# Spacing the first gathers of a mixture-of-experts loop: five at once, then two each behind the weights of tiles 3 and 4

**Trace summary.** One profiled execution on the slowest core, in us unless ns is written; L12 is line 12 of the kernel. 1 busy time (PEld: TensorE's weight loads), 2 busy tenths in 40 slices (PEclk: granted clock), 3 DMA queues, 4 the chain that ended last, 5 costly groups with the idle time before them and its releaser, 6 DMA issues.

```text
span 417.2 us, 8465 instructions
## 1 busy us (share of the span) xinstructions
PE 370.9 (89%) x2962; PEld 337.4 (81%) x2962; DVE 310.3 (74%) x475; ACT 262.2 (63%) x508; POOL 260.9 (63%) x190
## 2 busy tenths in 40 slices
PE   8389999995898988999999899999998388998996
PEld 8278999995664477899998789999898377998996
DVE  4745544552799699999999999999978854454662
ACT  3315433340497999999999999999736415243431
POOL 7055667653001009999999999999970044766754
PEclk9689999999799999999999999999999789999999
DMA  6926621111930269544454444444327231111110
GB/s 216 338 57 188 173 55 48 43 33 33 355 148 4 50 151 22 167 144 127 129 157 157 127 127 152 160 133 127 115 97 308 62 68 34 46 41 46 40 40 32
DMA packets 42730, 47.47 MB, mean 114 GB/s; under 512 B 13313, under 2 KB 34370, under 8 KB 42178
## 3 DMA queue, kind: packets, MB, share of 16 engines
q1 hardware_dynamic: 37634, 39.72, 32.6%
q0 software_dynamic: 2944, 6.13, 6.1%
q10 hardware_dynamic: 2112, 1.08, 1.2%
HBM read 37.38 MB, written 9.54 MB: 112 GB/s over the span
## 4 chain that ended last, share of the span: by engine, by line
ACT 27%; PE 20%; DVE 19%; POOL 4%; issue 4%; DVEq 0%; POOLq 0%; ACTq 0%
ACT phase L1051 12%; ACT phase L1061 10%; PE psum L661 10%; DVE phase L967 8%; PE psum L673 5%; POOL w_sb L884 4%; DVE xc L1295 4%; PE psum L336 1%; DVE x_tok L1013 1%; ACT dt L921 1%; DVE xc L1291 1%; PE psum L1152 1%; PE psum L1184 1%; PE psum L649 1%; DVE stats L1021 1%
## 5 line engine op out<-in xcount | busy, mean ns | idle before, releaser
L884 POOL TENSOR_TENSOR w_sb<-phase,w_sb 128x1024 f32<-128x1024 f32 x62 | 144.6, 2372 | 0.0
L967 DVE TENSOR_TENSOR_SCAN phase<-phase,psum 128x1024 f32<-128x1024 f32 x64 | 142.4, 2272 | 2.6 <-PE psum L1134 2.2
L661 PE MATMUL psum<-phase 128*128 128x128 f32 x736 | 92.2, 277 | 4.8 <-issue 2.9
L661 PEld LDWEIGHTS psum<-phase 128*128 128x128 f32 x736 | 86.8, 192 | 6.4 <-issue 4.0
L374 POOL DMA_INDIRECT phase<-token_rows,token_row x46 | 47.5, 1032 | 54.3 <-DVE token_row L476 25.7
L1051 ACT ACTIVATE phase<-dtxT,B_cols 128x256 f32<-128x256 f32 x192 | 80.2, 507 | 0.2
L1152 PE MATMUL psum<-ident,w_sb 128*128 128x128 f32 x512 | 67.5, 276 | 3.2 <-DVE silu_z L960 0.9
L1061 ACT ACTIVATE phase<-dt,neg_A 128x1024 f32<-128x1024 f32 x64 | 70.0, 1149 | 0.0
L497 DVE TENSOR_TENSOR phase<-phase,psum 128x512 f32<-128x512 f32 x46 | 31.5, 684 | 44.4 <-PE psum L661 26.4
L1152 PEld LDWEIGHTS psum<-ident,w_sb 128*128 128x128 f32 x512 | 56.5, 141 | 8.6 <-POOL w_sb L884 7.0
L566 ACT ACTIVATE phase<-psum 128x512 f32<-128x512 f32 x46 | 27.4, 595 | 51.3 <-PE psum L661 26.7
(11 more groups left out here) (180 smaller groups left out, 401.9 us busy)
## 6 DMA issues: line engine op xcount, KB each, us to landing
w_sb<-c_rows SPq DMA_DIRECT2D x32, 512.0 KB, 3.8
w_sb<-ffn_w SPq DMA_DIRECT2D x16, 512.0 KB, 7.5
B_diag<-dt SPq DMA_DIRECT2D x4, 1024.0 KB, 10.4
phase<-B_diag SPq DMA_DIRECT2D x32, 128.0 KB, 3.8
w_sb<-ffn_w SPq DMA_DIRECT2D x8, 256.0 KB, 8.0
token_rows<-x_tok SPq DMA_DIRECT2D x4, 264.0 KB, 5.1
token_rows<-x_tok ACTq DMA_DIRECT2D x4, 264.0 KB, 5.9
x_tok<-attn_x SPq DMA_DIRECT2D x4, 256.0 KB, 4.2
```

The costliest lines, as they stand in the source:

```text
L661: last = nc.tensor.matmul(psum[:, 2 * k + part, c * P:(c + 1) * P], w1_tile[:, t % W1_RING, part * F + c * P:part * F + (c + 1) * P], xsT_ ...
L884: nc.gpsimd.tensor_tensor(hC[:, k % HC_RING, :], H[:, k % H_RING, :], C_sb[:, j % C_RING, :], ALU.mult).then_inc(M["hC_ready"], 1)
L967: nc.vector.tensor_tensor_scan(H[:, k % H_RING, :], dA[:, k % DECAY_RING, :], dBx_bank[k % SLOTS], 0.0, ALU.mult, ALU.add).then_inc(M["sca ...
```

**Starting point.**

| | before |
|---|---|
| median of 3 executions | 420.54 us (419.83 to 420.69) |
| the profiled execution, its own time | 418.93 us |
| its span | 417.2 us |
| TensorE matmul (PE) busy | 370.9 us, 89% |
| DVE busy | 310.3 us, 74% |
| ScalarE (ACT) busy | 262.2 us, 63% |
| GpSimd (POOL) busy | 260.9 us, 63% |
| granted TensorE clock, mean | 0.966 |

**Reference program.**

```python
def _L0_ffn_ref(hidden_states, router_w, router_b, w1, w2):
    x = hidden_states.reshape(-1, d)                 # 2048 x 128
    route = softmax(x @ router_w + router_b)         # 8 experts
    max_prob, max_ind = max(route), argmax(route)
    for e in range(num_experts):
        h = x @ w1[e]                                # 128 x 1024
        a, g = jnp.split(h, 2, axis=1)
        y = jax.nn.silu(a) * g @ w2[e]               # 512 x 128
        out = jnp.where((max_ind == e)[:, None], y, out)
    return out * max_prob
...
x = x + 0.5 * _L0_ffn_ref(_layernorm(x), ...)
x = x + _L0_attn_ref(_layernorm(x), ...)             # scan over 1024 steps, 16 states
x = x + 0.5 * _L0_ffn_ref(_layernorm(x), ...)
```

**Modification.** GpSimd issues gathers 0 to 4 at once. Gathers 5 and 6 wait until DVE has copied the weights of tile 3, and gathers 7 and 8 until it has copied those of tile 4. Then scatter t and gather t + 9 follow by turns, which is the order of before. In the first loop the weights of experts 5, 6 and 7 wait for the landing of gathers 2, 3 and 4, where it was 2, 5 and 8; each still waits for the weights before it.

```diff
-    XS_RING, AHEAD, YS_RING = 10, 8, 4
+    XS_RING, AT_ONCE, AHEAD, YS_RING = 10, 5, 9, 4
...
-    LATE_BEHIND = (2, 5, 8)
+    LATE_BEHIND = (2, 3, 4)
...
             pool.wait_ge(f["row_stored"], 16 * NG)
             pool.wait_ge(f["token_row_ready"], 1)
-            for t in range(AHEAD):
+            for t in range(AT_ONCE):
                 gather(t)
+            for t in range(AT_ONCE, AHEAD, 2):
+                pool.wait_ge(f["w1_ready"], W1_RING + (t - AT_ONCE) // 2 + 1)
+                gather(t)
+                gather(t + 1)
             for t in range(SLOT_TILES):
+                scatter(t)
                 if t + AHEAD < SLOT_TILES:
                     gather(t + AHEAD)
-                scatter(t)
```

**Estimate beforehand.** TensorE was taken to set the pace, 23 tiles at some 2.8 us each. Of 0.89 + 1.54 = 2.4 us of stalls, 1.0 us would go, late gathers adding nothing: 419.5 us, range 417.9 to 421.2.

**After the run.** About level: a run takes 0.31% more time than it did.

| | before | after |
|---|---|---|
| median | 420.48 us (419.02 to 422.92, 34 executions) | 421.96 us (419.29 to 425.15, 34 executions) |
| ratio after / before | | 1.0031, 95% interval 1.0016 to 1.0045 |
| span of the profiled execution | 417.2 us | 420.9 us |

The change makes the kernel slower by 0.31%, about 1.3 us. The forecast was 1.0 us faster. The changed source has four lines more, so L552 of before is L556 after, L560 is L564, L497 is L501.

What follows compares the result with a forecast made beforehand.

Steps and rivals of the forecast that it cites:

- a gain from the stalls: First tiles of both expert loops: of 2.4 us TensorE loses to stalls, somewhat under half, 1.0 us, would be saved.
- 2.7 us from issue to use: Second loop before: a gather issued at 338.02 us has its tile normalised at 340.70 us; applied to delayed gather 7.
- ScalarE waits 2 us: Gather 7, behind tile 4's weights, would land near 356.0 us; its normalisation ran at 354.1, so ScalarE waits 2 us.
- most is slack: TensorE wants gather 7's tile only after tile 5, so most of ScalarE's 2 us wait would cost nothing.
- The stalls of 0.89 and 1.54 us shrink: First tiles of both loops: ScalarE and DVE stall on something the transfer burst slows, not a dependency; delaying gathers saves 1.0 us.
- The first scatter slides by 1.6 us: GpSimd's first scatter comes 1.6 us later; at 2.6 us per tile beside TensorE's 2.8, GpSimd catches up slowly.
- The late experts' weights hardly move: The late experts' weights keep nearly their times, since each still waits for the landing of the one before.
- The strongest way to the other side: Late gathers hold ScalarE beyond its lead in both loops, 1 us each, stalls unchanged: 422.5 us; slower had chance 0.16.

**Why the prediction was wrong.**

**The main cause of the outcome.** The kernel got 0.31% slower because gathers 5 to 8 are issued too late. The proof is the kernel with gathers 5 and 6 put back into the first batch. Gathers 7 and 8 stayed spaced, behind the weights of tile 3 in place of tile 4, and the new order of the late weights was kept. It ran at 0.9940 of before (0.9908 to 0.9971), while the changed kernel on the same chip ran at 1.0043 (1.0017 to 1.0069). Holding all four one tile longer made the kernel 2.4% slower than before.

What this does first is shown too. ScalarE works in order and normalises tile 5 before it applies the activation to tile 2. Gather 5 started at 34.60 us in the first loop and 351.17 us in the second, and ScalarE could go on only at 37.16 and 354.74 us. It stood idle for 2.44 and 3.59 us with tile 2's activation behind it. With gathers 5 and 6 put back there is no such wait, and with the gathers one tile later the waits are 5.71 and 5.24 us, and TensorE stands 2.40 and 1.63 us for the normalisation of tile 5.

How the waits of the changed kernel itself reach the end of the loop is not shown. In its first loop TensorE ran through ScalarE's wait for gather 5 and lost 1.33 us around that for gather 6 (3.58 us). In the second it stood 0.42 us after the wait for gather 5, was still ahead of the kernel before at the down product of tile 3 (16.3 against 16.7 us from the loop's first matmul), and fell behind at the next. There ScalarE waited 3.39 us for a signal of another engine, late by the rows, while GpSimd issued the held gathers, scatters and gathers without a longer pause than 0.80 us from 351.17 to 362.09 us. Before, it had paused 4.97 us behind the first nine gathers. This second way of losing time, a longer unbroken run of GpSimd's DMAs with late signals beside it, fits the kernel with gathers 5 and 6 put back as well as the first does: there GpSimd pauses 3.86 us before the first scatter of the first loop, and in the second its run from gather 7 on is 5.2 us long, not 10.9. It was not tested apart from ScalarE's waits.

**The step that failed: a gain from the stalls, and waits priced at nothing.** The prediction took 1.0 us off for stalls that would shrink, and added nothing for late gathers, because "ScalarE waits 2 us" for gather 7 and "most is slack". The duration was fair: 2.7 us from issue to use was read from the first gather of the second loop, and gather 5 took 2.6 and 3.6 us. But only gather 7 was put through the sum. For gather 5 these are the rows of the second loop before:

```profile
348.84 0.85 DVE L488 COPY phase<-w_sb 128x1024 f32 x1
...
351.56 0.50 ACT L552 ACTIVATE phase<-phase 128x128 f32<-128x128 f32 x1
```

The first is the copy of tile 3's weights, done at 349.7 us, the second the normalisation of tile 5. With 2.7 us to its use gather 5 would be there at 352.4 us by this estimate, 0.8 us late even with the stall left in place. Without the stall ScalarE comes to tile 5 earlier still: it was free at 34.7 us in the first loop and at 351.2 us in the second, and gather 5 was issued at 34.60 and 351.17 us, so nearly all of its time to landing was a wait. Gains and waits had to be taken together, since the stall that the forecast hoped to remove would have covered the later gather. The slack was also judged by when TensorE wants the late tile itself, not by what stands behind it in ScalarE's queue. That the lead matters is shown by normalising three tiles ahead in place of four, with all gathers at once: 1.44% slower. In place of 1.0 us less the kernel took about 1.3 us more.

**The stalls of 0.89 and 1.54 us shrink, since the burst of gathers slows something.** These are the idle times of TensorE in the first tiles of the two loops before, while ScalarE and DVE stood still. In the first loop TensorE reached the second down product 9.9 us after its first expert matmul, against 11.2 us before. By the third it was 0.5 us behind (14.5 against 14.0 us). In the second loop 1.06 of 1.54 us stayed. In three other first loops with held gathers TensorE stopped inside a product at 41 to 45 us, and ScalarE resumed from a wait of 2.0 to 2.4 us for a late signal. There the stall had moved behind the held gathers. The ground that the prediction gave, that the gathers beside it slow something, is not proved, but the traces speak for it rather than against it: with the seven first gathers at once the stall is there (TensorE idle 1.30 and 1.59 us), and gathers 7 and 8 were issued in the midst of it, at 34.24 and 35.49 us. It ended 1.1 us after the last of them. What was wrong is the expectation that this spacing would thin the burst out: the held gathers closed up with the first scatters. What delays the signals was not found.

**The first scatter slides by 1.6 us.** It didn't. Counted from the first expert matmul it came at 11.1 us against 11.6 us before in the first loop, and at 11.6 us in both in the second. So GpSimd didn't start its scatters late. What changed is the pause before them, 0.30 and 0.80 us against 3.88 and 4.97 us before.

**The late experts' weights hardly move.** Expert 6's weights started at 36.09 us in place of 35.57, expert 7's at 42.19 in place of 40.42. That holds for expert 6; expert 7's came 1.8 us later. Expert 6's now travel beside gather 6, which took 6.0 us to its use in one profile of the changed kernel and 4.7 us in the other. With the weights of experts 6 and 7 held behind the gathers it took 3.8 us and the kernel stayed at 1.0030, so this collision is a side matter; and the same order of weights with seven gathers at once lost nothing.

**The strongest way to the other side**, as it was written down, was late gathers that hold ScalarE in both loops, 1 us each with the stalls left as they are, 422.5 us. The measured median was 421.96 us. The direction and ScalarE's waits were right; that the number is close is in part luck, since ScalarE's waits were 2.4 to 3.6 us and the early stalls didn't stay as they were. Taking gather 5 through the rows, as above, would have made it the main case.

**What stays open.** Spacing in one loop alone gave 1.0025 and 1.0029 with intervals that reach below 1, so how the loss divides between the loops isn't settled. Whether ScalarE's waits or the longer run of GpSimd's DMAs carries the loss isn't either; a kernel with gathers 5 to 8 held as here and a pause before the first scatter would tell them apart. Nor is it known why seven at once beats the kernel before: its profiled loops (72.0 and 71.3 us) aren't shorter than those of before (71.4 and 71.0 us), which were profiled at another time.

**What to carry to other kernels.**

Before a prefetch is held back, write down for each transfer of the held batch the time of its release, add the time to landing that a row shows, and compare with the moment at which the consumer's queue comes to it, in the state that the change is hoped to bring. On an engine that works in order the cost of a late operand is set by what stands behind the waiting instruction, so every transfer of the batch has to be put through this sum, the first above all, not only the last. Look also at what the issuing engine does next: a batch that is held back can close up with the work behind it. Trying several sizes of the first batch (here five, seven and nine gathers) told more than the whole change or none of it.

**What the runs showed of the hardware.**

**TensorE's clock between the loops.** TensorE does nothing for 6.2 us after the first loop. The 32 matmuls that follow ran partly at half clock, and for how long differs from one execution to the next. The stretches 104 to 108 and 108 to 112 us before (columns: us, PE busy and count, granted clock, DMA share, GB/s):

```profile
104.00:108.00 4.00, 2.28 (x11) 0.50 0.81 230
108.00:112.00 4.00, 3.66 (x28) 0.87 1.04 413
```

and after:

```profile
104.00:108.00 4.00, 1.21 (x6) 0.50 0.60 174
108.00:112.00 4.00, 4.00 (x20) 0.50 0.95 349
```

Granted clock 0.50 is the lower of its two levels, 1.2 of 2.4 GHz. The 32 matmuls took 5.41 us in one and 6.65 us in the other. Over ten profiles the part between the loops took either 243.1 us (four times) or 244.4 to 244.8 us (six times). The changed kernel had one of each and the kernel before the shorter, so a difference of 1.5 us between two single profiles of this kernel proves nothing about a change.

**A gather's time beside other transfers.** From issue to use a gather of 128 rows of 528 bytes took 2.6 us as the first of the held batch in the first loop, 3.6 us as the same in the second loop, and, as the second of the batch in the first loop, 4.6 to 6.0 us in three profiles with 768 KB of weights beside it and 3.8 us in one without. The Trainium skill, "DMA: Bandwidth & Descriptors", section "Anatomy of one DMA — SWDGE (gpsimd) path", gives a fixed cost of about 2.0 us and bytes / 436e3 on top, which makes an estimate of 2.2 us for 67.6 KB. The shortest of the held gathers in the changed kernel's trace took 2.56 us, with its 0.94 us on GpSimd in it, 0.4 us more than the estimate. The trace doesn't show how the time divides.

**Rows of TensorE that end before others see it.** In the first loop before, the transposition that ScalarE waited for has ended by 33.6 us in the rows, ScalarE was free from 33.9 us, and it and DVE resumed together at 37.0 us. The Trainium skill, "Perfetto Trace Analysis", section "Summary: the profiler window per engine type", says that TensorE's ends are estimated and that the propagation of its semaphores is hidden. The trace is in line with that as far as it goes: 3.07 us of idle time with the producer's row long ended. What fills it isn't shown. In eight of the ten profiles a wait of this kind stands in the first tiles of the first loop, and each ended 0.9 to 1.4 us after GpSimd had finished an unbroken run of DMAs.
